# First cross attention with one-pass scores and keys spread by transfers; the feed-forward behind it and the norms rearranged

**Profiler page.** One profiled execution on the slowest core, in us unless ns is written; L12 is line 12 of the kernel. 1 busy time (PEld: TensorE's weight loads), 2 busy tenths in 40 slices (PEclk: granted clock), 3 DMA queues, 4 the chain that ended last, 5 costly groups with the idle time before them and its releaser, 6 DMA issues.

```text
span 2123.5 us, 24133 instructions
## 1 busy us (share of the span) xinstructions
PE 1821.0 (86%) x7976; PEld 1239.4 (58%) x7976; DVE 1233.4 (58%) x2086; ACT 604.7 (28%) x1822; POOL 379.1 (18%) x300
## 2 busy tenths in 40 slices
PE   5999766999999998898599898998989984699879
PEld 2555343676667666345477676776767763455434
DVE  5899865263635356574653635536355475656485
ACT  1455353231313132251221413214132131211121
POOL 0444132201020200000503213032030305000000
PEclk9899888899999999999699999999999996799989
DMA  5000010000000012100011111111111104000000
GB/s 190 0 0 0 9 68 0 1 23 15 22 15 22 15 60 80 55 0 1 13 40 37 52 53 46 40 36 50 56 46 40 36 13 135 26 0 0 0 11 30
DMA packets 21795, 71.01 MB, mean 33 GB/s; under 512 B 3176, under 2 KB 4520, under 8 KB 18552
## 3 DMA queue, kind: packets, MB, share of 16 engines
q1 hardware_dynamic: 17112, 56.39, 7.5%
q0 software_dynamic: 4640, 14.09, 2.4%
HBM read 62.74 MB, written 7.73 MB: 33 GB/s over the span
## 4 chain that ended last, share of the span: by engine, by line
PE 63%; DVE 17%; issue 6%; DVEq 4%; ACT 3%; ACTq 3%; POOL 2%; DMA 1%; POOLq 1%; SPq 0%
PE bank L71 30%; PE bank L1911 7%; PE bank L893 4%; PE bank L1948 4%; PE bank L836 4%; PE bank L1189 3%; DVE slab L1084 2%; PE bank L871 2%; DVE small L424 2%; ACTq L956 2%; DVE small L1076 1%; PE bank L1391 1%; DVEq L431 1%; DVE slab L1107 1%; DVE slab L437 1%
## 5 line engine op out<-in xcount | busy, mean ns | idle before, releaser
L71 PE MATMUL bank<-x_part,x_part 128*128 128x512 f32 (+2 forms) x2176 | 619.8, 405 | 10.1 <-DVE X L1125 10.1
L71 PEld LDWEIGHTS bank<-x_part,x_part 128*128 128x128 f32 (+2 forms) x2176 | 401.7, 188 | 121.9 <-DVE X L1125 22.7
L986 POOL TENSOR_TENSOR x_part<-slab,x_part 128x2048 fp32r<-128x2048 f32 (+5 forms) x50 | 158.1, 3181 | 407.3 <-ACTq L923 406.6
L953 ACT ACTIVATE slab<-bank,small 128x128 f32<-128x128 f32 (+1 forms) x384 | 149.6, 402 | 187.1 <-DVE small L1076 185.9
L71 PE MATMUL bank<-x_part_-4096_65,x_part 128*128 128x512 f32 x512 | 165.3, 401 | 9.3 <-DVE slab L1055 7.6
L893 PE MATMUL bank<-slab 128*96 128x512 f32 (+1 forms) x256 | 129.7, 608 | 47.8 <-DVE slab L1107 47.8
L1911 PE MATMUL bank<-slab 128*128 128x512 f32 (+1 forms) x384 | 150.1, 548 | 0.7 <-ACT slab L1828 0.7
L836 PEld LDWEIGHTS bank<-slab 96*128 96x128 f32 (+1 forms) x1024 | 127.6, 193 | 25.4 <-issue 24.2
L1076 DVE TENSOR_REDUCE small<-bank 128x4 f32<-128x512 f32 (+1 forms) x96 | 83.1, 866 | 96.4 <-PE bank L836 96.4
L836 PE MATMUL bank<-slab 96*128 96x128 f32 (+1 forms) x1024 | 130.9, 276 | 0.0
L71 PE MATMUL bank<-x_part_-4096_49,x_part 128*96 128x512 f32 x384 | 124.6, 399 | 1.7 <-DVE x_part L1031 1.7
(11 more groups left out here) (258 smaller groups left out, 2798.2 us busy)
## 6 DMA issues: line engine op xcount, KB each, us to landing
slab<-in_wq SPq DMA_DIRECT2D x8, 1024.0 KB, 4.8
slab<-in_wo SPq DMA_DIRECT2D x8, 1024.0 KB, 4.8
slab<-in_ctxT SPq DMA_DIRECT2D x2, 2048.0 KB, 7.8
quantised_gate_up<-slab SPq DMA_DIRECT2D x16, 256.0 KB
slab<-in_wq SPq DMA_DIRECT2D x4, 768.0 KB, 4.3
slab<-in_wo SPq DMA_DIRECT2D x4, 768.0 KB, 5.5
X<-in_x SPq DMA_DIRECT2D x2, 1024.0 KB, 6.8
slab<-in_mask SPq DMA_DIRECT2D x1, 2048.0 KB, 10.6
```

What stands on the lines that cost most here:

```text
L71: mm = pe.matmul(to, l, r, start=first and i == 0, stop=last and i == 2)
L953: act.activation(Eb[b % 2][:, at:at + nk], bank[:, 2 * (b % 2) + at // 512, at % 512:at % 512 + nk], ACT.Exp, bias=nm[b % 2][:, h:h + 1], ...
L986: pool.tensor_tensor(low_[0:n], w[0:n], high[0:n].bitcast(F32), ALU.subtract)
```

**Timings so far.**

| what | value |
|---|---|
| time, median of 3 runs | 2126.49 us (2123.53 to 2126.74) |
| the profiled execution's own time, and its span | 2125.33 us, 2123.5 us |
| busy share of the span: PE, DVE, ACT, POOL | 86%, 58%, 28%, 18% |

**Computes.**

```python
def _L0_xattn_ref(...):
    # q, k from the normed x, v from the context; 32 patches of W = 128
    scores = jnp.where(mp[:, :, None, :] > 0, scores, -1e9)
    attn = jax.nn.softmax(scores, axis=-1)
    o = jnp.einsum('bhij,bhdj->bhdi', attn, vh).reshape(BN, DK, W)
    o = jax.nn.gelu(o, approximate=False)
    out = jnp.einsum('de,bew->bdw', Wo, o) + bo[:, None]
    ...
    return out * masks

x = x + jnp.tanh(g_xattn[0]) * _L0_xattn_ref(_layernorm(x), ctx, mask, ...)
x = x + jnp.tanh(g_ffn[0]) * _L0_ffn_ref(_layernorm(x), ...)   # int8-style gate, up, down
...  # three more such layers
```

**Change tried.**

- Scores: q and k are split into a high and a low part and stacked over 96 rows (high x high, low x high, high x low), with two more rows that carry the mask; a half (four heads) is one product in fp32r, a one-pass format. The keys come into their block-diagonal places by 32 small transfers per batch, issued by SyncE, half of the first batch's by ScalarE.
- The exponentials are turned unscaled; GpSimd spreads the inverse sums, TensorE turns them, and VectorE multiplies the output, once for two patches. Of four turned tiles of two patches, ScalarE copies one.
- Batch b + 2 is projected inside the loop, in the patches of batch b. Loops are written out.
- First feed-forward: its weights are scaled by GpSimd and split into two fp32r parts inside the loop of the attention, its products run in two passes; ScalarE takes the norm and the SiLU's scale, and one rounding step moves into the copies of the turned tiles.
- Every norm's variances come in two parts, of the first 6 batches and of the last 2.

```diff
+            for c in halves:
+                to = x0_kbd[u][c].bitcast(F32).rearrange("p (n h j) -> p n h j", n=KC, h=4)
+                for part, k in enumerate((x0_kh[u], x0_kh[u], x0_kl[u])):
+                    k = k.bitcast(F32)
+                    for h in range(4):
+                        at = DK0 + (c * 4 + h) * DH0
+                        e.dma_start(to[part * 32 + h * DH0:part * 32 + (h + 1) * DH0, :, h, :],
+                                    k[at:at + DH0, :].rearrange("p (n j) -> p n j", n=KC)).then_inc(s0_kbd[u], 16)
+                for h in range(4):
+                    e.dma_start(to[96:98, :, h, :], x0_neg[u].bitcast(F32)[96:98, :].rearrange("p (n j) -> p n j", n=KC))                     .then_inc(s0_kbd[u], 16)
...
         def sp_x0(sp):
+            sp.wait_ge(s0_kl, 1)
+            spread(sp, 0, (0,))
+            for b in range(1, B):
+                if b >= 2:
+                    sp.wait_ge(s0_V, b - 1)
+                    sp.dma_start(x0_c[b % 2], t["ctx"][b]).then_inc(s0_c[b % 2], 16)
+                sp.wait_ge(s0_kl, b + 1)
+                if b >= 2:
+                    sp.wait_ge(s0_S, 8 * (b - 1))
+                spread(sp, b, (0, 1))
...
-                pe.matmul(bank[:, 2 * u + c, :], x0_qs[u][0:65, :], x0_kbd[u][0:65, c * 512:(c + 1) * 512],
-                          start=True, stop=True).then_inc(s0_S, 1)
...
+                pe.matmul(bank[:, (2 * n + c) % 3, :], x0_Q[b % 3][c][:, p * P:(p + 1) * P],
+                          x0_kbd[b % 2][c][:, p * D:(p + 1) * D], start=True, stop=True).then_inc(s0_S, 1)
...
+            for n in range(PATCH):
+                more = n + 1 < PATCH
+                if more:
+                    S(n + 1, 0)
+                T(n, 0)
+                if n:
+                    O(n - 1, 1)
+                if more:
+                    S(n + 1, 1)
+                T(n, 1)
+                if n:
+                    R(n - 1)
+                O(n, 0)
+                project(n)
...
+            for n in range(PATCH):            # ScalarE
+                b, p = (n - 1) // KC, (n - 1) % KC
+                if n and p in (1, 2) and b + 2 < B:
+                    q_high(b + 2, p - 1, 7)
+                if n and p == 3 and b + 1 < B:
+                    v_out(b + 1, 7)
+                if n + 1 < PATCH:
+                    exps(n + 1, 0)
+                if n and p == 0 and b + 2 < B:
+                    k_high(b + 2)
+                if n + 1 < PATCH:
+                    exps(n + 1, 1)
...
+                if n % 2:
+                    act.wait_ge(s0_T, 2 * n + 2)
+                    act.activation(x0_ET[2 * (n % 2) + 1], bank[:, 4, :], ACT.Copy).then_inc(s0_ET2, 1)
...
-            def en(n, u, c):
-                dve.tensor_tensor(e3, e3, rc0[r].unsqueeze(2).to_broadcast([P, 4, P]), ALU.mult).then_inc(s0_EN, 1)
...
+            for n in range(PATCH):            # VectorE
+                b, p = (n - 1) // KC, (n - 1) % KC
+                ahead = n > 0 and b + 2 < B
+                if n + 1 < PATCH:
+                    mx(n + 1, 0)
+                if ahead and p == 0:
+                    k_out(b + 2, 7)
+                if ahead and p in (1, 2):
+                    q_low(b + 2, p - 1, 7)
+                et(n, 0)
+                if n + 1 < PATCH:
+                    mx(n + 1, 1)
+                inverse(n)
+                if n % 2 == 0:
+                    et(n, 1)
+                if ahead and p == 0:
+                    k_low(b + 2)
+                if ahead and p == 2 and b + 3 < B:
+                    normed(b + 3)
+                    masks(b + 3)
+                if n >= 2 and n % 2 == 0:
+                    o_out(n // 2 - 1)
...
-                        mm = pe.matmul(bank[:, 2 + u, s * I0:(s + 1) * I0], f0_qT[u][:, s, k * P:(k + 1) * P],
-                                       w[:, k, :], start=(k == 0), stop=(k == KC - 1))
+                        for i in range(2):
+                            mm = pe.matmul(bank[:, 2 + b % 2, s * I0:(s + 1) * I0], f0_qT[b % 2][:, s, k * P:(k + 1) * P],
+                                           w[i][:, k, :], start=(k == i == 0), stop=(k == KC - 1 and i == 1))
...
+            if isinstance(b, int) and b == EARLY - 1:       # dve_moments
+                dve_variances(dve, 0, EARLY)
+            if isinstance(b, int) and b == B - 1:
+                dve_variances(dve, EARLY, B)
```

More of the change, by code:

```diff
@@ L166, in barrier, with dve_variances @@
             e.wait_ge(s_bar, 4 * layer_no[who])
-        norm_no = {"DVE": 0, "POOL": 0}
+        EARLY = 6
+        norm_no = {"DVE": 0}
+        def dve_variances(dve, first, last):
+            dve.drain()
+            for b in range(first, last):
+                dve.bn_aggr(mv[:, b, :], st[:, b, :])
+            dve.drain()
+            dve.tensor_scalar(veps[:, first:last], mv[:, first:last, 1], EPS, None, ALU.add).then_inc(s_var, 1)
         def dve_moments(dve, b):
@@ L173, in dve_moments, with dve_stats_rest, pool_rstd @@
             dve.bn_stats(st[:, ds(b, 1), :].rearrange("p a n -> p (a n)"), Xb(b))
+            if isinstance(b, int) and b == EARLY - 1:
+                dve_variances(dve, 0, EARLY)
+            if isinstance(b, int) and b == B - 1:
+                dve_variances(dve, EARLY, B)
         def dve_stats(dve, scale=None):
             norm_no["DVE"] += 1
[L178 to L183, removed]
+            dve.wait_ge(s_rstd, 2 * norm_no["DVE"] - 1)
             if scale is not None:
-                dve.tensor_scalar(rstd2[:, :], rstd[:, :], scale, None, ALU.mult)
+                dve.tensor_scalar(rstd2[:, 0:EARLY], rstd[:, 0:EARLY], scale, None, ALU.mult)
                 dve.drain()
[L188 to L191, removed]
+        def dve_stats_rest(dve, scale=None):
+            dve.wait_ge(s_rstd, 2 * norm_no["DVE"])
+            if scale is not None:
+                dve.tensor_scalar(rstd2[:, EARLY:B], rstd[:, EARLY:B], scale, None, ALU.mult)
+                dve.drain()
+        def pool_rstd(pool, layer, part):
+            first, last = ((0, EARLY), (EARLY, B))[part]
+            pool.wait_ge(s_var, 2 * layer + part + 1)
+            pool.tensor_tensor(rstd[:, first:last], veps[:, first:last], nhalf[:, first:last], ALU.pow).then_inc(s_rstd, 1)
         def norm(dve, dst, b, r=None):
@@ L205, in build @@
         o = WG
-        x0_w = view(take(192), 192)
+        x0_w = view(take(X0_W), X0_W)
         x0_wo = view(take(P), P)
[L208 to L222, removed]
+        x0_c = [view(take(D), D) for _ in range(2)]
+        x0_xn = [view(take(D), D) for _ in range(2)]
@@ new lines, in build @@
+        x0_Q = [[parts12("x0_q", take(D), 1, D)[:, 0, :] for _ in range(2)] for _ in range(3)]
+        x0_kbd = [[parts12("x0_kbd", take(4 * D), 1, 4 * D)[:, 0, :] for _ in range(2)] for _ in range(2)]
+        x0_vs = [view(take(KC * H0 * 72), KC * H0 * 72).rearrange("p (n m) -> p n m", n=KC) for _ in range(2)]
+        ring = take(8 * D)
+        x0_E = [view(ring + i * D, D) for i in range(4)]
+        x0_ET = [view(ring + (4 + i) * D, D) for i in range(4)]
+        x0_rb = [view(take(DK0), DK0) for _ in range(2)]
@@ L223, in build @@
+        x0_g = [view(ring + i * D, D) for i in range(2)]
+        x0_y = [view(ring + (2 + i) * D, D) for i in range(2)]
+        x0_oT = view(0, B * D)
+        x0_kh, x0_kl = ([parts12("x0_k", (2 * i + u) * D, 1, D)[:, 0, :] for u in range(2)] for i in range(2))
+        x0_kf, x0_m = view(4 * D, D), view(5 * D, D)
+        x0_neg = [parts12("x0_neg", (6 + u) * D, 1, D)[:, 0, :] for u in range(2)]
         maskB = xflat
         nm0 = [small[:, i * 4:i * 4 + 4] for i in range(4)]
-        sm0 = [small[:, 16 + i * 4:20 + i * 4] for i in range(4)]
@@ L232, in build, with spread @@
         flat = lambda ap: ap.rearrange("p a b -> p (a b)")
-        def sp_x0(sp):
[L235 to L241, removed]
+        N_SPREAD = 2 * 4 * (3 + 1)
+        NW6 = NW0 // 6
+        def spread(e, b, halves):
+            u = b % 2
+            for c in halves:
[8 more added lines that the diff above has]
+                    e.dma_start(to[96:98, :, h, :], x0_neg[u].bitcast(F32)[96:98, :].rearrange("p (n j) -> p n j", n=KC))                     .then_inc(s0_kbd[u], 16)
@@ L274, in T @@
[L274 to L283, removed]
+                pe.matmul(bank[:, to, :], x0_w[:, X0_K:X0_V], x0_xn[b % 2], start=True, stop=True).then_inc(s0_K, 1)
@@ new lines, in q_of, with v_of @@
+            def q_of(b, c, to):
+                pe.matmul(bank[0:96, to, :], x0_w[:, 96 * c:96 * (c + 1)], x0_xn[b % 2], start=True,
+                          stop=True).then_inc(s0_Q, 1)
+            def v_of(b, to):
+                pe.wait_ge(s0_c[b % 2], (b // 2) * 16 + 16)
+                for p in range(KC):
+                    mm = pe.matmul(bank[:, to, p * DK0:(p + 1) * DK0], x0_c[b % 2][:, p * P:(p + 1) * P],
+                                   x0_w[:, X0_V:X0_W], start=True, stop=True)
+                mm.then_inc(s0_V, 1)
```

(345 more changed lines are left out.)

438 lines of the change are left out of this document (188 added, 250 removed).

**Effect.** The edit saved 1.8% of the run time.

The changed kernel takes 2088.96 us (median of 4 runs, 2086.81 to 2090.57) against 2126.61 us before: ratio 0.9822, 95% interval 0.9805 to 0.984. The direction is the one forecast, but 37.7 us came instead of 90, and the time lies above the range of 2005 to 2075 us.

What follows compares the result with a forecast made beforehand. VectorE was taken as the attention loop's limit. Savings of 32 us in the loop, 18 at its start, 28 in the feed-forward and 12 in norms made 90 us: 2037 us forecast, between 2005 and 2075 us.

Steps and rivals of the forecast that it cites:

- An issue holds SyncE for 0.43 us, so 32 of them take 14 us of a batch's 19 us: near the limit, not over it: First cross attention's loop: SyncE issues 32 key transfers per batch at 0.43 us each, 14 us, fitting within 19 us.
- a dear issue: Rival: small-piece transfers cost SyncE 1.8 us each, six batches wait 58 us instead of 19, about 2270 us; slower given 0.04.
- the gain of the loop: First cross attention's loop, 32 patches: 186 us before, 154 us after, 32 us saved.
- VectorE as the limit of the loop: First cross attention's loop: VectorE limits it at 5.8 us a patch before; after, 4.2 us, with waits 4.8 us.
- the 154 us: First cross attention's loop after the change: 32 patches at 4.8 us with waits, 32 us saved.
- A loop that starts near 36 us, 18 us saved: Start of the kernel: projections of all eight batches no longer precede the attention loop, so it starts near 36 us.
- The feed-forward in 71 us: First feed-forward: 99 us becomes 71 us through two-pass products, shorter VectorE and ScalarE chains, earlier weights; 28 us saved.
- Norms, 12 us: Six later layer norms: computing six batches' variances before the last batches end hides about 2 us each, 12 us.

**Why the prediction was wrong.**

**The main cause.** The kernel became faster by 37.7 us because the feed-forward lost 17.5 us, the later norms 12.1 us and the attention 9 us. It did not become faster by 90 us because the new attention loop goes at the pace at which one queue issues its key transfers: 32 a batch, 23.4 us a batch, where TensorE, the next limit, needs 19.8 us. With 24 transfers a batch in place of 32 (the mask rows left out from the second batch on) the kernel took 2061.43 us, with 40 (eight more that nothing reads) 2127.36 us, against 2088.96 us with 32. Of the 52 us that did not come, about 31 are missing in the loop, 11 at the start and 10 in the feed-forward.

- **"An issue holds SyncE for 0.43 us, so 32 of them take 14 us of a batch's 19 us: near the limit, not over it": this step failed.** The 0.43 us was read from a weight load out of device memory. The small copies from SBUF to SBUF take 0.73 us for keys and 0.66 us for mask rows, start to start, so 32 of them and a context load take 23.4 us. The queue that was to have 5 us to spare was 3.6 us over TensorE's pace; in seven batches that is 25 us, and 25.4 us is what the loop shortened by with 24 transfers a batch. The prediction had named a dear issue as the strongest way to the other side, at 1.8 us an issue and 2270 us. No run shows 1.8 us; at 0.7 us the queue took the gain of the loop (1.4 us came of 32) and not more.
- **VectorE as the limit of the loop, before and after: right before, wrong after, and the 154 us near by luck.** Before, VectorE was busy for 174.6 of the loop's 186.3 us and stood in the chain of waits, with TensorE at 172.8 us close behind. For after, the sum was 4.2 us of VectorE a patch, 4.8 us with waits, 154 us in all. With 24 transfers a batch and an earlier start the loop took 156.6 us from the first maximum to GELU, but VectorE was busy for 116.7 us of it, 3.6 us a patch, and TensorE for 148.5 us. TensorE's own work after the change, projections included, was not added up.
- **A loop that starts near 36 us, 18 us saved: 7.1 us came.** ScalarE issues half of the first batch's transfers itself, from 23.8 to 36.0 us, ahead of the copies that the second batch's keys and all queries wait for. TensorE's first product, moreover, waits until 18.2 us for a 32 KB load queued behind large ones. With these two moved the first maximum came at 41.4 us instead of 49.6 us, and the kernel took 2080.17 us. Most of it is ScalarE's order: with the load moved, SyncE's first key transfer began only 1.3 us earlier, since GpSimd clears the keys' places until 19.7 us.
- **The feed-forward in 71 us: 80.7 us came.** The order of the steps was not looked at: VectorE took a later tile's scales ahead of the step that ScalarE and the next tile waited for, which closed a ring of 8.5 to 8.8 us a tile through four engines. With the two steps exchanged the layer took 70.9 us and the kernel 2077.48 us. The 17.5 us that did come go with less work (TensorE busy for 45.6 us instead of 63.4 us, VectorE for 39.7 instead of 56.9 us); which part of the change gave how much was not tried apart.
- **Norms, 12 us: right.** What follows the feed-forward became 12.1 us shorter. From the end of the last moments to the first normed tile, the six later norms took 18.0 us before and take 6.1 us after. At one such norm VectorE's timeline shows how; before, then after:

```profile
1015.25 0.69 DVE L173 BATCH_NORM_STATS2 st<-X 128x6 f32<-128x512 f32 x1
...
1018.83 5.19 DVE L195 TENSOR_SCALAR slab<-X,mv,rstd 128x512 f32<-128x512 f32 x2 [1.81 <-POOL rstd L191]
```

```profile
980.52 0.69 DVE L190 BATCH_NORM_STATS2 st<-X 128x6 f32<-128x512 f32 x1
981.29 0.25 DVE L183 BATCH_NORM_AGGREGATE mv<-st 128x2 f32<-128x6 f32 x2
981.61 0.17 DVE L185 TENSOR_SCALAR veps<-mv 128x2 f32<-128x2 f32 x1
982.00 1.00 DVE L218 TENSOR_SCALAR slab<-X,mv,rstd 128x512 f32<-128x512 f32 x2 [0.22 <-DVEq L173]
```

Here it was 2.9 us, and is 0.8 us.

Which part of a small copy's issue makes it 0.7 us instead of 0.4 us was not tried, nor was a second queue for the key transfers inside the loop. At the start, where two queues issued at the same time, each took 0.7 us a transfer.

**What to carry to other kernels.**

Work that moves from an engine to transfers becomes a count of issues on one queue: multiply the count per step by the price of an issue of that very kind, and compare it with the step of the engine that is to become the limit. A small copy can cost its queue more than a load of a quarter megabyte (0.69 against 0.39 us here), and an issuing engine that also computes starts nothing else meanwhile (ScalarE's next copy waited 13.0 us). In a loop whose engines are all about half idle, look for an engine that takes a later tile's step ahead of the one that the others wait for.

**What was not expected of the hardware.**

- The issue of a copy within SBUF of 16 KB over 8 rows takes 0.69 us of the queue (median of 180, 0.67 at least), of 4 KB over 2 rows 0.62 us, on ScalarE's queue 0.70 us; a load of 256 KB over 128 rows takes 0.39 us in the same queue. Less data did not make an issue shorter in proportion.
- Four transfers of 4 KB more in each half batch, which no engine reads, cost 38.4 us in a kernel of 2089 us, while the DMA engines were busy for 13% of the loop's time (64 to 184 us).
